# Naming ScalarE's function tables by hand in a macaron block with a selective scan, with one table set for exponential and logarithm

### What does this kernel compute?

```python
# B, L, D = 8, 512, 512;  E, N, DT, DC = 1024, 16, 128, 4;  I = 2048
def ffn(x):                       # x @ w_gate, x @ w_up: (D, I);  w_down: (I, D)
    h = silu(x @ w_gate) * (x @ w_up)
    h = keep_2_largest_of_each_4(h)          # by magnitude, along I
    return h @ w_down

def mamba(x):
    xn = x * rsqrt(mean(x * x) + EPS) * norm_w
    skip, u = xn @ W_skip.T, xn @ W_in.T
    u = silu(causal_conv(u, conv_w) + conv_b)            # 4 taps per channel
    delta = softplus(u @ Wd1.T @ Wd2.T + bd2)
    Bt, Ct, A = u @ WB.T, u @ WC.T, -exp(A_log)
    h = exp(delta_l * A) * h + (delta_l * u_l) * B_l     # step over l, state (E, N)
    y_l = sum_n h * C_l
    return ((y + u * W_D) * silu(skip)) @ W_out.T

x = x + 0.5 * ffn(layernorm(x))
x = x + mamba(layernorm(x))
x = x + 0.5 * ffn(layernorm(x))
```

### What was edited?

ScalarE's program names each table set itself. A helper keeps the name of the set that was loaded last and emits a load only if another is asked for. Exp and Ln ask for one set that holds both; SiLU and softplus ask for one each. Copies, squares, scalings and absolute values ask for none, except that an absolute value behind a softplus asks for the set of Exp. No other instruction, wait or order is changed.

```diff
+EXP_TABLE, SILU_TABLE, SOFTPLUS_TABLE = "natural_log_exp_and_others", "silu_and_others", "softplus"
...
         def _(act):
             units_done = [0]
+            loaded = [None]
+
+            def table(name):
+
+                if loaded[0] != name:
+                    nc.scalar.preload_act_table_set(name)
+                    loaded[0] = name
 
             def unit(u):
...
                 if v == 0:
                     wait_delta(act, b, half)
+                table(EXP_TABLE)
                 if u >= BANKS:
                     act.wait_ge(sem["weighted_ready"], u - BANKS + 1)
...
             def silu(pair):
                 s, j = divmod(pair, 4)
+                table(SILU_TABLE)
                 act.wait_ge(sem["product_ready"], gate_of(pair) + 1)
...
             def magnitude(pair):
 
+                if loaded[0] == SOFTPLUS_TABLE:
+                    table(EXP_TABLE)
                 s, j = divmod(pair, 4)
...
                 double = plan.norms[i][0] == "M"
+                table(EXP_TABLE)
                 wait_job(act, key)
                 nc.scalar.activation(rt, bank_of(key)[:], ACT.Ln, bias=eps[:, 1:2] if double else eps[:, 0:1],
...
             def silu_u(b, e):
+                table(SILU_TABLE)
                 wait_read(act, ("in", b, e))
...
             def silu_skip(key):
+                table(SILU_TABLE)
                 _, b, e = key
...
             def copy_delta(key):
                 _, b, e = key
+                table(SOFTPLUS_TABLE)
                 wait_job(act, key)
...
             def negative_a():
+                table(EXP_TABLE)
                 act.wait_ge(sem["params_loaded"], 16 * PARAMS)
```

### What does the profiler show before the change?

One profiled execution on the slowest core, in us unless ns is written; L12 is line 12 of the kernel. 1 busy time (PEld: TensorE's weight loads), 2 busy tenths in 40 slices (PEclk: granted clock), 3 DMA queues, 4 the chain that ended last, 5 costly groups with the idle time before them and its releaser, 6 DMA issues. The chain is left out here.

```text
span 3600.7 us, 39012 instructions
## 1 busy us (share of the span) xinstructions
PE 3360.2 (93%) x11958; PEld 2122.7 (59%) x12020; DVE 3027.7 (84%) x3597; ACT 2061.7 (57%) x2805; POOL 2594.9 (72%) x1625
## 2 busy tenths in 40 slices
PE   8999999999999999999999999988989889988899
PEld 6775566556655665566555565555545555555467
DVE  5546998788999889988898899988998988999934
ACT  5546657567565765566565675565555566454422
POOL 1316876667877779768787678868888878979913
PEclk9999999999999999999999999999999989999999
DMA  9656566657756676566665675647646556645433
GB/s 356 219 188 192 176 207 222 205 176 221 215 175 210 202 227 200 171 203 208 187 205 176 202 230 169 221 138 215 222 124 210 172 178 220 187 149 184 139 120 114
DMA packets 243470, 696.45 MB, mean 193 GB/s; under 512 B 23536, under 2 KB 23792, under 8 KB 233584
## 3 DMA queue, kind: packets, MB, share of 16 engines
q1 hardware_dynamic: 173632, 559.72, 45.1%
q10 hardware_dynamic: 69632, 134.23, 15.6%
HBM read 619.94 MB, written 76.55 MB: 193 GB/s over the span
## 5 line engine op out<-in xcount | busy, mean ns | idle before, releaser
L1381 POOL TENSOR_TENSOR scan_in<-du,scan_rows 128x512 f32<-128x512 f32 x1024 | 1312.8, 1294 | 700.9 <-DVE decay L1255 612.1
L1255 DVE TENSOR_TENSOR_SCAN decay<-decay,scan_in 128x512 f32<-128x512 f32 x1024 | 1252.4, 1223 | 157.0 <-ACT decay L865 150.9
L865 ACT ACTIVATE decay<-delta,small 128x512 f32<-128x512 f32 x1024 | 699.4, 689 | 935.4 <-DVE scan_out L1265 928.7
L1394 POOL TENSOR_TENSOR y<-y,scan_out 128x1024 f32<-128x1024 f32 x512 | 1227.0, 2397 | 0.6 <-DVE scan_out L1265 0.6
L637 PE MATMUL main<-zhi,wunit 128*128 128x512 f32 x2048 | 909.9, 444 | 62.1 <-DVE cmp L1195 38.3
L729 PE MATMUL side<-h,wdown 128*128 128x512 f32 x1760 | 801.8, 599 | 24.2 <-ACT sq L988 12.6
L639 PE MATMUL main<-zhi,wunit 128*128 128x512 f32 x2048 | 817.7, 399 | 0.0
L638 PE MATMUL main<-zlo,wunit 128*128 128x512 f32 x2048 | 816.7, 399 | 0.0
L1265 DVE TENSOR_TENSOR scan_out<-decay,scan_rows 128x512 f32<-128x512 f32 x1024 | 702.9, 686 | 27.6 <-POOL y L1394 2.2
L729 PEld LDWEIGHTS side<-h,wdown 128*128 128x128 f32 x1760 | 334.5, 191 | 392.7 <-issue 350.2
L637 PEld LDWEIGHTS main<-zhi,wunit 128*128 128x128 f32 x2048 | 390.2, 191 | 233.6 <-issue 89.5
(11 more groups left out here) (117 smaller groups left out, 3192.8 us busy)
## 6 DMA issues: line engine op xcount, KB each, us to landing
wunit<-hl_dram SPq DMA_DIRECT2D x480, 512.0 KB, 4.3
scan_rows<-bc_dram ACTq DMA_DIRECT2D x256, 512.0 KB, 5.7
wdown<-down_w_dram SPq DMA_DIRECT2D x256, 256.0 KB, 3.2
wmam<-mam_dram SPq DMA_DIRECT2D x128, 512.0 KB, 4.1
hl_dram<-wunit SPq DMA_DIRECT2D x32, 512.0 KB, 4.6
skip_dram<-skb SPq DMA_DIRECT2D x64, 256.0 KB, 4.2
delta<-skip_dram SPq DMA_DIRECT2D x16, 1024.0 KB, 6.7
wmam<-wout_dram SPq DMA_DIRECT2D x32, 512.0 KB, 4.3
```

The lines of the kernel that those rows point to most:

```text
L865: nc.scalar.activation(decay[u % BANKS][:], delta[:, e, :], ACT.Exp, scale=aneg[:, e * N + n:e * N + n + 1]).then_inc(sem["decay_ready"], 1)
L1255: nc.vector.tensor_tensor_scan(decay[u % BANKS][:], decay[u % BANKS][:], db[u % INPUTS][:], 0.0, ALU.mult, ALU.add).then_inc(sem["state_re ...
L1381: nc.gpsimd.tensor_tensor(db[u % INPUTS][:], du[:, e, :], rows[m % ROWS][:, 0, :], ALU.mult).then_inc(sem["input_ready"], 1)
L1394: nc.gpsimd.tensor_tensor(y[:, e:e + 2, :], y[:, e:e + 2, :], scan_out[:, k:k + 2, :], ALU.add).then_inc(sem["sum_ready"], 1)
```

### How long did it take before?

| | |
|---|---|
| time, median of 3 runs | 3607.23 us (3604.5 to 3607.34) |
| profiled execution, span | 3600.7 us |
| TensorE (PE) busy | 3360.2 us, 93% |
| VectorE (DVE) busy | 3027.7 us, 84% |
| GpSimd (POOL) busy | 2594.9 us, 72% |
| ScalarE (ACT) busy | 2061.7 us, 57% |
| ScalarE table loads at the scan's Exp (L865) | 191, 245.1 us |
| ScalarE table loads at the feed-forward SiLU (L889) | 110, 141.1 us |
| table loads at the other SiLU lines (L1014, L1007) | 67, 86.0 us |
| table loads at softplus (L1037) | 30, 38.5 us |
| table loads at the norms' Ln and Exp (L988, L991) | 48, 61.6 us |

### Did it help?

Run time stayed within half a per cent, down by 0.43%.

The changed kernel takes 3590.14 us (median of 5 runs, 3583.97 to 3594.42) against 3606.55 us for the kernel before (now 5 runs, 3601.37 to 3607.34): 16.4 us less, ratio 0.9957 with a 95% interval of 0.9945 to 0.9969. The profiled execution has a span of 3582.0 us, 18.7 us less than the one of before.

The account below looks back on a forecast made before the run. TensorE was taken as the full engine, with VectorE beside it in the later scan stages, not ScalarE. The terms 2.6 + 7 + 1 = about 10 us gave 3607 - 10 = 3597 us, range 3585 to 3609 us.

Parts of the forecast that it names:

- Count of loads: At the 24 norms: 24 loads between Ln and Exp and 16 ahead of Ln go, 40 loads, 51 us of ScalarE.
- Little of it on the path: Of the 51 us of ScalarE's loads little lies on the path; they cost time only where ScalarE's result comes last.
- First and last norm 2.6 us: At these two exposed norms VectorE waits 7.2 us for each root; 1.28 us of each goes, 2.6 us in all.
- The norms inside the scans 7 us: In 16 norms inside the scans, half of 41 us reaches VectorE and a third of that the end: 7 us.
- TensorE's waits 1 us on top: TensorE's waits for L988, 12.6 us in four places, give perhaps 1 us more.
- An earlier root helps because the scan's Exps behind it start earlier: In 16 norms inside the scans, a root 2.57 us earlier lets the Exps behind it start earlier; VectorE's gain follows.
- The way to the other side: Earlier root shifting the interleaving, or joint-set Exp 10 ns slower over 1024 uses, costs 10 us: 3617 us; slower by over 0.2%: 0.12.

Follow-up runs that it names:

- the second experiment: The changed kernel with one more load of the joint set between each norm's Ln and Exp (24 loads back, 432): 3590.21 us against 3605.99 us, ratio 0.9955.

### Why the prediction had the direction right and the size low

The kernel became 16.4 us faster (3606.55 to 3590.14 us). The prediction was 3597 us, 10 us faster, with 3585 to 3609 us as the range.

- **Cause of the measured outcome: 45 table loads of 1.28 us have gone at the norms, and at some of them VectorE was waiting for ScalarE.** With the same loads named by hand, but with Ln and the scan's Exp in sets of their own (453 loads instead of 408), the kernel took 3605.5 us against 3606.0 us, ratio 1.0003. Putting 10 of the loads back at five norms cost 10.7 us more than putting 22 others back at twelve norms. So neither the way in which loads are placed nor another pace of Exp (688 against 689 ns) plays a part that the runs resolve. With both functions asked from one set, the trace has no load between Ln and Exp in any of the 24 norms, and none ahead of Ln in the 21 in which that set was already there.
- **Count of loads: too low.** The prediction took 40 loads, on the guess that the load ahead of Ln goes in 16 of the 24 norms. It went in 21, in all but the first three, as the joint set was the one loaded last more often than guessed; 45 loads went. This is no large part of the miss, since most loads are worth nothing.
- **Little of it on the path: right.** ScalarE lost 60 us of busy time and the kernel 16 us. TensorE was busy for 93% of the span and VectorE for 84%, and ScalarE for 57%.
- **First and last norm 2.6 us: slightly low.** VectorE's wait for these two roots fell from 14.4 to 11.0 us, by 3.4 us. At the last norm both loads went, not one, and the wait there fell by 2.1 us. At the first it fell by 1.3 us, but three other kernels with the same code up to that point waited 0.9 us longer there, so that part is not resolved.
- **The norms inside the scans 7 us: the term that was mis-sized.** The prediction took half of the loads' 41 us to reach VectorE, and a third of that the end. The measured share left for these norms is 16.4 - 3.4 = 13 us. The half was about right: VectorE's waits for Exps and roots inside the scans fell by 16.5 + 6.0 = 22.5 us, where the prediction had 20.5 us (its roots inside the scans had no wait; seven had one). The third was wrong: 13 of 22.5 us is well over half. Nor is it an even share of all loads. Putting 22 loads back in twelve norms left the kernel at 3587.5 us; putting only 10 back, in five norms, brought it to 3598.2 us, so those 10 loads, 12.8 us of ScalarE's time, were worth 10.7 us, within some 5 us. There VectorE had run out of work: at one of them it waited 1.56 and 2.00 us for two Exps behind the norm, and 0.99 us in all with the loads gone. Where it was inside a long scaling when the Exps came (3.91 us at another norm), the same two loads were free. At two more norms VectorE had waited 0.81 us for the root; the wait went, the scaling behind it took 0.9 us longer, and nothing came of it. So at five norms what reached VectorE's waits reached the end nearly in full, and elsewhere only part of it or nothing did.
- **TensorE's waits 1 us on top: not confirmed as a term of its own.** They fell from 12.6 to 6.8 us in four places. At one of them, 1.6 us of it, VectorE was waiting for the same root (2.8 us): one delay seen from two engines. At the other three each wait fell by 1.4 us; they belong to the norms that stay open below, and no run puts loads back at those alone.
- **An earlier root helps because the scan's Exps behind it start earlier: mostly right.** With as many loads as before, but behind the root, the kernel took 3599.0 us against 3606.0 us: about 7 of 16 us stay with the earlier root, and 9 hang on when ScalarE gets to the scan's Exps, with some 5 us of uncertainty. In its trace VectorE gains nothing any more on the kernel before at four of the five norms (0.1 us or less each), and at one, at which VectorE waited 2.8 us for the root itself, it still gains 1.9 of 2.7 us.
- **The way to the other side** (a shifted interleaving or a slower Exp, 3617 us) did not come: Exp kept its pace, and outside the norms VectorE's start times shift against those of the kernel before by 1 to 2 us in both directions, also in the kernel with separate sets, whose time did not change.

What stays open: how much the other norms hold (the first, and numbers 7, 15, 19, 21 and 22 counted from 0). Across numbers 7, 21 and 22 VectorE gains 0.6 to 0.8 us each on the kernel before; at norm 15 the gain varies between executions (1.7 us in the changed kernel, and as much in the one with Ln and Exp in separate sets, whose time was that of before). How the two loads of one norm add up, too, is read from one trace each; the timed intervals are too wide for it.

### What carries over to other kernels?

Count table loads in ScalarE's stream and ask of each who is waiting when it runs: here one that sat where the next engine waited for ScalarE was worth up to its full 1.28 us (two at norm 18 took 2.57 us off VectorE's waits), unless something else then held that engine as long (at norm 4 the 0.81 us of a wait went and the scaling behind it took 0.91 us longer), and 22 loads in slack cost nothing that the runs resolve. The set that holds both Ln and Exp saved two loads at each of the 21 norms that found it loaded already and one at each of the other three, and the loads ahead of the scan's Exp stayed at 191. A start-by-start comparison of the same instructions in two traces shows at which places a change pays; put the cost back at those places alone, and at the others alone, to test it.

### What did the runs show of the hardware?

A table load took 1283 ns in every one of these kernels (453 loads in the kernel before, 408 in the kernel after), also where the set asked for was the one already loaded, as in the 24 loads between Ln and Exp of the second experiment. From the start of Ln to the start of the Exp behind it the trace has 2.00 us with a load (the kernel before) and 0.70 us without (norms 3 to 22 of the kernel after, 0.71 us at two of them): 1.30 us for a load, 0.02 us more than its own duration. Those 0.02 us are in Ln: it took 687 to 692 ns behind a load in the kernel before and 665 to 679 ns in these twenty norms of the kernel after; with a load behind it but none ahead, in the second experiment, the step was 1.98 us in nineteen of the same twenty norms and 1.99 us in one.
